# Criss-cross attention on 8 cores: residual halves loaded into used-up places, statistics in PSUM, operand sums on GpSimd

### What is the reference?

```python
q = x @ Wq + bq;  k = x @ Wk + bk;  v = x @ Wv + bv
sv = einsum('bhwc,bgwc->bhwg', q, k)      # along the column, own position masked
sh = einsum('bhwc,bhuc->bhwu', q, k)      # along the row
a  = softmax(concatenate([sv, sh], axis=-1), axis=-1)
av, ah = a[..., :H], a[..., H:]
y  = einsum('bhwg,bgwc->bhwc', av, v) + einsum('bhwu,bhuc->bhwc', ah, v)
out = y * gamma + x
```

### Which lines change?

Four things. `mixed` is stored by channels, rows and columns instead of by groups, channels, rows and columns. From the second pair on, the halves RIGHT_2, RIGHT_1 and LEFT_2 of x are loaded not into `xo` but into the places in `mixed` that the pair before has used up, once the products that read those places are done; LEFT_1 keeps its tile, and SP's order of loads and stores in stage C is another. Stage B keeps the turned row statistics and two small per-query vectors in PSUM instead of copying them out, and has three score banks instead of four. The sums t1 and t2 move from DVE to POOL, which now makes all four, and the last pair takes its sixth product before its fifth.

```diff
-    mixed = Place(nc, SBUF_BASE, kq_at).tensor("mixed", [P, GR, KC, R, W])
+    mixed = Place(nc, SBUF_BASE, kq_at).tensor("mixed", [P, KC, H, W])
...
-    B_Z, B_PT, B_S, B_NMAX, B_SUM, B_F = (0, 1, 2), 3, (4, 5, 6, 7), 1, 2, 4
+    B_Z, B_PT, B_S, B_STATS, B_F = (0, 1, 2), 3, (4, 6, 7), 5, 4
...
+    nmax_row_t = bank[B_STATS][0:H, 0:W]
+    sum_row_t = bank[B_STATS][0:H, W:2 * W]
+    row_part, inv = ([bank[B_STATS][0:H, 2 * W + (2 * i + j) * SC:2 * W + (2 * i + j + 1) * SC] for j in range(2)] for i in range(2))
...
+    def order(p):
+        return (0, 1, 2, 3, 5, 4, 6) if p == PAIRS - 1 else range(N)
+
+    XO_AFTER = {RIGHT_2: 4, RIGHT_1: 6, LEFT_2: 6}
+
+    def xo(p, b):
+        if p == 0 or b == LEFT_1:
+            return xo_first[b][:, :, :]
+        return mixed[:, b, 2 * (p - 1) * R:2 * p * R, :].rearrange("c (g r) w -> c g (r w)", g=2)
...
     def load_xo(b, p):
...
+            elif b == LEFT_1:
+                sp.wait_ge(stored[b], p * 16)
             else:
-                sp.wait_ge(stored[b], p * 16)
-            sp.dma_start(xo[b][:, :, :], x_half(xt, p, b)).then_inc(xo_loaded[b], 16)
+                sp.wait_ge(product_made, 2 * (N * (p - 1) + XO_AFTER[b] + 1))
+            sp.dma_start(xo(p, b), x_half(xt, p, b)).then_inc(xo_loaded[b], 16)
...
         load_xr(1)
-        load_xo(LEFT_1, 0)
         load_exps(2)
         load_xr(2)
         load_exps(3)
-        for b in (RIGHT_2, RIGHT_1, LEFT_2):
+        for b in (LEFT_1, RIGHT_2, RIGHT_1, LEFT_2):
             load_xo(b, 0)
         load_xr(3)
-        for p in range(PAIRS):
-            more = p < PAIRS - 1
+        for p in range(PAIRS - 1):
             store_out(LEFT_1, p)
             if p < PAIRS - 2:
                 load_exps(2 * p + 4)
                 load_xr(2 * p + 4)
-            if more:
-                load_xo(LEFT_1, p + 1)
-            if p < PAIRS - 2:
                 load_exps(2 * p + 5)
                 load_xr(2 * p + 5)
+            load_xo(LEFT_1, p + 1)
+            load_xo(RIGHT_2, p + 1)
             store_out(RIGHT_2, p)
             store_out(RIGHT_1, p)
-            if more:
-                load_xo(RIGHT_2, p + 1)
-                store_out(LEFT_2, p)
-                load_xo(RIGHT_1, p + 1)
-                load_xo(LEFT_2, p + 1)
+            load_xo(RIGHT_1, p + 1)
+            load_xo(LEFT_2, p + 1)
+            store_out(LEFT_2, p)
+
+        for b in (LEFT_1, RIGHT_1, RIGHT_2):
+            store_out(b, PAIRS - 1)
...
         def sum_operands(p):
-            pool.wait_ge(t2_made, p + 1)
+            pool.wait_ge(row_added, 4 * (p + 1))
+            if p >= 1:
+                pool.wait_ge(product_made, 2 * (N * (p - 1) + 3))
+            nc.gpsimd.tensor_tensor(operand(p, 2), part(p, 0, 1), part(p, 0, 0), ALU.subtract).then_inc(t_made, 1)
+
+            pool.wait_ge(t_made, 4 * p + 1)
             pool.wait_ge(op_lo_made, N * p + 2)
-            nc.gpsimd.tensor_tensor(operand(p, 6), part(p, 1, 0), operand(p, 3), ALU.subtract).then_inc(t4_made, 1)
-            nc.gpsimd.tensor_tensor(operand(p, 4), part(p, 1, 1), part(p, 0, 1), ALU.subtract).then_inc(t3_made, 1)
+            nc.gpsimd.tensor_tensor(operand(p, 3), part(p, 1, 1), operand(p, 2), ALU.subtract).then_inc(t_made, 1)
+
+            pool.wait_ge(t_made, 4 * p + 2)
+            nc.gpsimd.tensor_tensor(operand(p, 6), part(p, 1, 0), operand(p, 3), ALU.subtract).then_inc(t_made, 1)
+
+            nc.gpsimd.tensor_tensor(operand(p, 4), part(p, 1, 1), part(p, 0, 1), ALU.subtract).then_inc(t_made, 1)
...
+            if i == 1:
+                pe.wait_ge(row_exps_made, GR - 2)
...
-            if i >= 4:
-                pe.wait_ge(col_scores_masked, i - 2)
+            pe.wait_ge(col_scores_masked, i - 1)
...
-        def turn_sums_back():
-            dve.wait_ge(sum_turned, 1)
-            nc.vector.tensor_copy(sum_row_t[:, :], bank[B_SUM][0:H, 0:W]).then_inc(sum_t_made, 1)
...
-                nc.vector.tensor_copy(nmax_row_t[:, :], bank[B_NMAX][0:H, 0:W]).then_inc(nmax_t_made, 1)
-                dve.wait_ge(nmax_t_made, 1)
...
-        make_t1(0)
-        make_t2(0)
         for p in range(PAIRS):
...
             if more:
                 split_low_half(p + 1, 0)
-                make_t1(p + 1)
             read_sum(p, 5)
             if more:
                 split_low_half(p + 1, 1)
-                make_t2(p + 1)
             read_sum(p, 6)
```

More of the change, by code:

```diff
@@ L126, in criss_cross_attention @@
     p_cols = [b.tensor(f"p_cols{i}", [H, SC, L]) for i in range(PC)]
-    per_query = b.tensor("per_query", [H, 8, 2, SC])
-    nmax_col, nmax, gap, sum_col, shrink, row_part, total, inv = (
-        [per_query[:, i, j, :] for j in range(2)] for i in range(8))
+    per_query = b.tensor("per_query", [H, 6, 2, SC])
+    nmax_col, nmax, gap, sum_col, shrink, total = ([per_query[:, i, j, :] for j in range(2)] for i in range(6))
     diag = b.tensor("diag", [L, L])
@@ L132, in criss_cross_attention @@
     sum_row = b.tensor("sum_row", [W, H])
-    nmax_row_t = b.tensor("nmax_row_t", [H, W])
-    sum_row_t = b.tensor("sum_row_t", [H, W])
     A12, A11, S1, S2, S3, S4, A22 = range(7)
@@ L155, in criss_cross_attention @@
     LEFT_1, RIGHT_2, RIGHT_1, LEFT_2 = range(4)
-    xo = [d.tensor(f"xo{i}", [P, KH, TOK]) for i in range(4)]
+    xo_first = [d.tensor(f"xo{i}", [P, KH, TOK]) for i in range(4)]
     t1_lo = nc.alloc_sbuf_tensor_at("t1_lo", [P, KH, TOK], FP32R, offset=d.offset)
     t1 = d.tensor("t1", [P, KH, TOK])
-    mixed_lo = [nc.alloc_sbuf_tensor_at(f"mixed_lo{g}", [P, KC, R, W], FP32R, offset=SBUF_BASE + g * 4 * KC * TOK) for g in range(GR)]
+    mixed_lo = [nc.alloc_sbuf_tensor_at(f"mixed_lo{half}", [P, KH, H, W], FP32R, offset=SBUF_BASE + half * 4 * KH * H * W) for half in range(2)]
     low = Place(nc, LOW_BASE, SBUF_BASE)
@@ L210, in criss_cross_attention @@
     nmax_turned = sem("nmax_turned")
-    nmax_t_made = sem("nmax_t_made")
     sum_turned = sem("sum_turned")
-    sum_t_made = sem("sum_t_made")
     xc_loaded = sems("xc_loaded", XC)
@@ L242, in criss_cross_attention @@
     row_added = sem("row_added")
[L243 to L246, removed]
+    t_made = sem("t_made")
     op_hi_made = sem("op_hi_made")
@@ L305, in mixed_col @@
     def mixed_col(i, s):
-        return mixed[:, :, :, :, i * S + s].rearrange("c g k r -> c k g r")
+        return mixed[:, :, :, i * S + s]
     def mixed_bank(s):
-        return bank[B_Z[s]][:, 0:KC * H].rearrange("c (k g r) -> c k g r", k=KC, r=R)
+        return bank[B_Z[s]][:, 0:KC * H].rearrange("c (k h) -> c k h", k=KC)
     PRODUCTS = ((A12, BETA, True), (A11, ALPHA, True), (S1, BETA, True), (S2, ALPHA, False), (S3, ALPHA, False),
@@ L316, in criss_cross_attention @@
     N = len(PRODUCTS)
-    def rows_flat(t):
-        return t.rearrange("c k r w -> c (k r w)")
     def part(p, half, side):
-        return rows_flat(mixed[:, 2 * p + side, half * KH:(half + 1) * KH, :, :])
+        rows = slice((2 * p + side) * R, (2 * p + side + 1) * R)
+        return mixed[:, half * KH:(half + 1) * KH, rows, :].rearrange("c k r w -> c k (r w)")
     def part_lo(p, half, side):
-        return rows_flat(mixed_lo[2 * p + side][:, half * KH:(half + 1) * KH, :, :])
-    def whole(t):
-        return t[:, :, :].rearrange("c k t -> c (k t)")
+        rows = slice((2 * p + side) * R, (2 * p + side + 1) * R)
+        return mixed_lo[half][:, :, rows, :].rearrange("c k r w -> c k (r w)")
     def operand(p, q):
         if q == 2:
-            return whole(t1)
+            return t1[:, :, :]
         half, side = ((1, 0), (0, 0), None, (0, 0), (0, 1), (1, 1), (1, 0))[q]
@@ L344, in operand_lo @@
         if q < 2:
-            return whole(op_lo[q])
+            return op_lo[q][:, :, :]
         if q == 2:
-            return whole(t1_lo)
+            return t1_lo[:, :, :]
         half, side = (None, None, None, (0, 0), (0, 1), (1, 1), (1, 0))[q]
         return part_lo(p, half, side)
+    def order(p):
[5 more added lines that the diff above has]
+        return mixed[:, b, 2 * (p - 1) * R:2 * p * R, :].rearrange("c (g r) w -> c g (r w)", g=2)
     def x_half(t, p, b):
@@ L462, in load_xo, with store_out @@
                 sp.wait_ge(factor_made, CH)
-            else:
-                sp.wait_ge(stored[b], p * 16)
-            sp.dma_start(xo[b][:, :, :], x_half(xt, p, b)).then_inc(xo_loaded[b], 16)
-        def wait_out(b, p):
+            elif b == LEFT_1:
+                sp.wait_ge(stored[b], p * 16)
+            else:
+                sp.wait_ge(product_made, 2 * (N * (p - 1) + XO_AFTER[b] + 1))
+            sp.dma_start(xo(p, b), x_half(xt, p, b)).then_inc(xo_loaded[b], 16)
+        def store_out(b, p):
             sp.wait_ge(alpha_read, 4 * p + {LEFT_1: 1, RIGHT_1: 2, RIGHT_2: 3, LEFT_2: 4}[b])
@@ L470, in wait_out @@
                 sp.wait_ge(beta_read, 3 * p + {LEFT_1: 1, RIGHT_2: 2, RIGHT_1: 3}[b])
-        def store_out(b, p):
-            wait_out(b, p)
```

(71 more changed lines are left out.)

### What does the profiler show before the change?

One profiled execution on the slowest core, in us unless ns is written; L12 is line 12 of the kernel. 1 busy time (PEld: TensorE's weight loads), 2 busy tenths in 40 slices (PEclk: granted clock), 3 DMA queues, 4 the chain that ended last, 5 costly groups with the idle time before them and its releaser, 6 DMA issues.

```text
span 481.2 us, 16597 instructions; the slowest of 8 cores (469.1 to 481.2 us)
## 1 busy us (share of the span) xinstructions
PE 449.6 (93%) x5759; PEld 411.4 (85%) x5762; DVE 387.9 (81%) x555; ACT 290.9 (60%) x764; POOL 152.8 (32%) x161
## 2 busy tenths in 40 slices
PE   8999999889999989889998999989799999799996
PEld 4799998578888877779997989989799999799985
DVE  3899998878888878599777878778668888587885
ACT  5599997689898888445435353534343435345461
POOL 6444444844444241142313132231213130313030
PEclk9999999999999999999999999999989999899999
DMA  8999994848887799598796978887887887878372
GB/s 211 324 309 329 304 301 159 204 122 200 205 198 175 197 220 221 122 281 202 220 226 190 235 209 218 236 192 223 193 262 203 212 225 210 228 206 224 106 229 100
DMA packets 40256, 103.84 MB, mean 216 GB/s; under 512 B 6384, under 2 KB 12272, under 8 KB 40176
## 3 DMA queue, kind: packets, MB, share of 16 engines
q1 hardware_dynamic: 40176, 102.79, 78.6%
HBM read 80.35 MB, written 22.41 MB: 214 GB/s over the span
## 4 chain that ended last, share of the span: by engine, by line
PE 60%; DMA 19%; DVE 9%; issue 7%; ACT 2%; POOL 2%; SPq 1%; DVEq 1%; ACTq 0%; POOLq 0%
DMA out<-xo 12%; PE banks L717 12%; PE banks L730 9%; PE banks L817 6%; DMA xo<-xt 6%; PE banks L824 6%; PE banks L818 6%; PE banks L633 4%; PE banks L626 4%; PE banks L629 3%; PE banks L644 3%; DVE xo L1201 3%; PE banks L609 3%; PE banks L614 2%; PE banks L662 2%
## 5 line engine op out<-in xcount | busy, mean ns | idle before, releaser
L817 PE MATMUL banks<-op_hi,w_hi 128*128 128x384 f32 x336 | 118.5, 353 | 12.5 <-DVE xo L1201 12.2
L818 PE MATMUL banks<-op_hi,w_lo 128*128 128x384 f32 x336 | 114.3, 340 | 0.0
L1201 DVE TENSOR_TENSOR xo<-banks,xo 128x768 f32<-128x768 f32 x83 | 78.3, 954 | 38.0 <-PE banks L824 37.5
L955 ACT CAST op_hi<-mixed 128x768 fp32r<-128x768 f32 x72 | 59.6, 831 | 55.0 <-PE banks L824 49.5
L963 ACT ACTIVATE xo<-xo,bias_out 128x384 f32<-128x384 f32 x96 | 53.9, 608 | 49.2 <-DMA xo<-xt 48.7
L717 PE MATMUL banks<-pt_cols,xc 128*64 128x96 f32 x1536 | 74.9, 251 | 5.2 <-issue 2.9
L585 POOL TENSOR_TENSOR e_in<-e_in,factor_t 96x384 f32<-96x384 f32 x24 | 23.6, 985 | 174.6 <-DMA e_in<-row_exps 161.4
L817 PEld LDWEIGHTS banks<-op_hi,w_hi 128*128 128x128 f32 x336 | 63.3, 188 | 16.7 <-issue 14.6
L717 PEld LDWEIGHTS banks<-pt_cols,xc 128*64 128x64 f32 x1536 | 67.0, 138 | 11.5 <-issue 7.6
L730 PEld LDWEIGHTS banks<-pt_rows,xr 32*128 32x128 f32 x2304 | 67.8, 189 | 8.0 <-issue 7.9
L730 PE MATMUL banks<-pt_rows,xr 32*128 32x96 f32 x2304 | 71.8, 275 | 1.4 <-DMA xr<-x 0.8
(11 more groups left out here) (86 smaller groups left out, 746.1 us busy)
## 6 DMA issues: line engine op xcount, KB each, us to landing
xc<-x SPq DMA_DIRECT2D x96, 192.0 KB, 4.3
xr<-x SPq DMA_DIRECT2D x96, 192.0 KB, 5.6
xo<-xt SPq DMA_DIRECT2D x48, 384.0 KB, 4.5
out<-xo SPq DMA_DIRECT2D x47, 384.0 KB, 4.7
xa<-xt SPq DMA_DIRECT2D x22, 768.0 KB, 10.4
row_exps<-e_rows SPq DMA_DIRECT2D x24, 144.0 KB, 4.0
e_in<-row_exps SPq DMA_DIRECT2D x24, 144.0 KB, 5.8
xa<-xt SPq DMA_DIRECT2D x8, 192.0 KB, 5.2
```

The lines of the kernel that those rows point to most:

```text
L817: nc.tensor.matmul(y, w_hi[weight][:, k, cols], hi[:, k, :], start=first and k == 0, stop=False, skip_group_check=True)
L818: nc.tensor.matmul(y, w_lo[weight][:, k, cols], hi[:, k, :], start=False, stop=False, skip_group_check=True)
L955: nc.scalar.copy(whole(op_hi[n % HI]), operand(p, q)).then_inc(op_hi_made, 1)
L1201: nc.vector.tensor_tensor(xo[b][:, :, :], banks[chain][:, :, 0:TOK], xo[b][:, :, :], ALU.add).then_inc(beta_read if chain == BETA else alp ...
```

### How fast was the old version?

| | |
|---|---|
| median of 3 runs | 485.57 us (481.23 to 486.06) |
| the profiled execution | 482.92 us, span of its slowest core 481.2 us |
| spans of the 8 cores | 469.1 to 481.2 us |
| granted PE clock, mean of a core | 0.986 to 1.000 |
| busy over the span | PE 93%, PEld 85%, DVE 81%, ACT 60%, POOL 32% |
| DMA | 216 GB/s, 78.6% of 16 engines' span in the data queue |

### What did the forecast say?

Stage C was taken as bound by PE's fixed order, with short waits once a pair. A 22 us wait against 12.2 us now, about 10 us more, less some 6 us given back, made 489 us, range 477 to 504.

### What happened to the run time?

The edit cost 6.0% of the run time.

The changed kernel takes 515.5 us (median of 4 timed runs) where the kernel before took 485.3 us beside it. The ratio is 1.060, 95% interval 1.052 to 1.069: 6% slower. In some executions of any of these kernels the cores of one die show a lower granted clock and take longer; the ratios, and the times given beside them, leave these out and compare both kernels on one chip. On the chips of the later experiments the kernel before took 474 to 478 and 476 to 483 us, so ratios, not microseconds, carry over.

A forecast was written before the change was run, and what follows sets the result against it.

The forecast's parts named there:

- The path: Stage C, each pair: late LEFT_1 load delays bias, high half, low half, last read_sum, then PE; issue 3.9 us later than before.
- The size of the wait: Stage C, PE before the first matmul of products: 1.6 to 3.8 us a pair, taken at 2 over 11 pairs, 22 us.
- the low end: Stage C wait of 1.6 us a pair: PE would go on at 300.8 with a 4.5 us landing, against 299.2 without wait.
- about 10 us more: Stage C net wait: 22 us forecast against the 12.2 us that PE lost waiting for read_sum before the change.
- the page's 4.5 us: Stage C: the profile page's median landing time, used for LEFT_1's load; PE would then go on at 300.8.
- the 6.8 us of the one row: Stage C: landing of one LEFT_1 load issued at 288.16; with it PE would go on at 303.0 after the change.
- What was to be given back: Earlier loads of the other three halves, relieved DVE, last pair and copies dropped in stage B: some 6 us back.
- the old waits: Stage C, kernel before: PE's first matmuls of products waited 12.2 us in all for read_sum on DVE.
- The sums on GpSimd: Stage C: POOL, 1.83 us a sum, has room for two more; t2 off the path saves about 0.96 us a pair.
- The rival: Stage C: LEFT_1 lands in some 3.5 us, nearly all 12.2 us and t2 return, about 475 us; faster by over 1%: 0.27.

### Why was the prediction right in its mechanism and wrong in its size?

The main cause of the 6% is one moved transfer. The load of the residual half LEFT_1 of the next pair now is issued behind the row loads that wait for the pair's last row mix, and ACT's fixed order has that half's bias ahead of an operand's high half on which PE's next product hangs. With that load alone put back ahead, the kernel took 468 to 470 us instead of 515.5, on a chip where the kernel before took 474 to 478 us; with only that load moved late in the kernel before, the ratio was 1.098; and with the load late but the bias behind the high half, 0.979.

- **The path.** The prediction named this path, from the load through bias, high half, low half and last read_sum to PE, and forecast slower. The trace after has each step of it: issue at 329.07, bias at 335.14, read_sum at 337.96, PE at 339.06. Its times for two parts of the path were right as well: the load goes out 1.9 us behind the end of the mix (median of ten pairs on eight cores) where 1.8 were summed, and from the landing to PE it is 4.0 us where 4.1 were.
- **The size of the wait: the step that failed.** From its rows it had 1.6 to 3.8 us a pair (its own terms give 1.5 for the low end) and took 2, over 11 pairs 22 us, on the way to "about 10 us more". Measured were 36.2 us on the slowest core: 3.5 us in each of ten pairs and 1.2 at the end of the kernel. The mean of the eight cores was 29.9 us, 2.9 a pair. The eleventh and last such load has no row loads ahead of it, and no wait behind it. What was mis-sized is the landing. The low end stood on the page's 4.5 us, a median over the loads of all x halves. LEFT_1's own load landed in 5.8 us in the changed kernel (median; 4.5 to 8.3), and in the kernel before in 6.5 us (3.4 to 9.4), near the 6.8 us of the one row that the prediction had of it. With 5.8 us its sum gives 2.8 us a pair.
- **The clock: a term left out.** Soon after the 3.2 us for which PE stood, its granted clock was 0.50 (the 1.2 GHz level) from 340.1 to 343.5 before it came back to 1.00; the mean fell from 0.995 to 0.970. Ten matmuls that nothing reads, put ahead of the second product of every pair but the first, brought 0.995 back and the ratio from 1.060 to 1.050, about 5 us, although those of the last pair filled no wait and cost 2.3 us. So the term is some 5 to 7 us, an estimate. The Trainium skill, page "TensorE: Matmul & The Clock Gate", section "What's actually happening", says that a clock gate passes half or all of the clock by how busy the engine has lately been; the trace agrees: in it the granted share is 0.50 or 1.00, and it falls behind stretches in which PE stood.
- **What was to be given back.** Some 6 us were credited to the other three loads, the relieved VectorE and stage B, beside the old waits. With the load early, everything else in the change came to 0.985 of the kernel before, about 7 us, and PE's wait before the products fell from a mean of 7.2 to 1.7 us in it. That leaves some 2 us for the rest, an estimate across two chips: the credit was on the high side, and it was set against a wait taken too small. On the means of the eight cores the account nearly closes: 22.7 us more wait and 5 to 7 for the clock less 2 is 26 to 28 us, an estimate, against the 28.5 us by which the mean span grew.
- **The sums on GpSimd.** The prediction had room for all four there and took t2 off the path at 0.96 us a pair. Putting t1 and t2 back on VectorE took PE 1.07 us longer a pair from the landing on, so that step held.
- **The rival.** Its way to "faster" was a landing in 3.5 us. The shortest of these loads' landings in ten pairs on eight cores was 4.5 us, so it never came. But its price, 475 us, was about right: once the wait was gone by another order, the ratios 0.985 and 0.979 are 478 and 475 of 485 us.

The predicted 489 us, range 477 to 504, thus missed by the wait (24 us more than before where 10 were summed, on the slowest core) and the clock behind it.

### What carries over to other kernels?

When a transfer's place in an in-order issue queue changes, write down what each of its new predecessors waits for, and follow the landing through the order of every engine that consumes it; here one ACT instruction in the wrong place was worth 8% of the time (1.060 against 0.979). Take the landing time from the same transfer in the same surroundings, not from a median over all that look alike. A load that comes late once a pair costs nothing if its consumer stands behind what the bottleneck engine needs next.

### What did the runs show of the hardware that was not expected?

VectorE's sums of two SBUF operands slowed down beside GpSimd's; those with an operand in PSUM did not. Timeline of the changed kernel:

```profile
329.36 0.96 DVE L1205 TENSOR_TENSOR mixed<-banks,mixed 128x768 f32<-128x768 f32 x1
329.44 1.85 POOL L596 TENSOR_TENSOR t<-mixed 128x768 f32<-128x768 f32 x1 [2.75 <-PE banks L835]
330.28 1.83 DVE L1185 TENSOR_TENSOR op_lo<-mixed,op_hi 128x768 fp32r<-128x768 f32 x1
```

The first, reading PSUM, took its usual 0.96 us beside the GpSimd sum; the mean of these sums is 953 ns, and was 954 in the kernel before. The second, started while that sum ran, ended 0.82 us after the GpSimd sum's end at 331.29: it took 1.83 us. The mean of these low halves rose from 956 to 1254 ns. In this pair it cost nothing: the low half was done at 332.11, and its matmuls on PE followed at 334.7 without a wait. The Trainium skill, page "SBUF — State Buffer", section "SBUF: two separate sides", states that a VectorE operation with two SBUF inputs and a GpSimd operation that reads SBUF exclude each other for the whole instruction; the trace agrees.

The mean granted clock overstates what it costs: (1 - 0.970) of 503 us is 15 us, and the fall from 0.995 is 13, an estimate from the table; filling the waits gave back some 5, or 7 with what the filling itself cost in the last pair.
